# Attention chunks run into each other: q and k by zero-one products, a chunk's end inside the next chunk's steps and the first expert tiles, retention scores in pairs

## The chip, the cores and the metric

The kernel runs on one core of a Trainium2 chip. The metric is the device time of one execution in microseconds (us), lower is better. TensorE (PE, with its weight loads PEld), VectorE (DVE), ScalarE (ACT), GpSimd (POOL) and the DMA queues run in parallel, each in its own order, and meet at semaphores.

## The reference, cut to what matters

2048 tokens of width 128 (8 sequences of 256) pass through three sublayers: a feed-forward block (softmax attention of 16 heads of 8, then a mixture of 8 experts, two chosen for each token), a retention block of 8 heads, and the same feed-forward block with the same weights again.

```python
x = x + 0.5 * ffn(layernorm(x))      # round 0
x = x + retention(layernorm(x))
x = x + 0.5 * ffn(layernorm(x))      # round 1
# ffn: 16 heads of 8, full softmax over 256 keys, then top-2 of 8 experts
qkv = h @ w_qkv + b_qkv
scores = einsum('bqhd,bkhd->bhqk', q, k) / sqrt(8); attn = softmax(scores)
x = x + (attn @ v) @ w_o + b_o
logits = layernorm(x) @ gate_w + gate_b; top-2, softmax of the two
moe = sum over the two of relu(h @ W1[e] + b1[e]) @ W2[e] + b2[e]
# retention: 8 heads of 64, rotary q and k, causal decay instead of softmax
scores = einsum('bhtd,bhsd->bhts', q, k) * 64**-0.5 * decay
o = groupnorm(scores @ v); out = (o * silu(g)) @ Wo
```

Everything is computed in float32 (q and k as two fp32r parts whose sum is the float32 value).

## The kernel before, in words

**Order of the whole.** `run` gives every engine the same sequence: round 0 of the attention (`run_ffn`), its expert stage (`experts`), the retention (`start_ret`, `run_ret`), round 1 of the attention, its expert stage. The order within each engine is written by hand, in one class for each engine and stage (`PeFfn`, `DveFfn`, `ActFfn`, `PoolFfn`, and so on).

**Attention.** A round has four chunks of 512 tokens (two sequences each). A chunk has a beginning (head), eight steps and an end (turn).

- Head of a chunk: the normalized rows `z` are transposed (`head_t`, L1137), q and k are made by eight float32 products of 512 columns with weights laid out in strips of 32 rows, so that the product already has copies of the 8 rows of a head at the places at which the scores need the parts (`query_key`, L1157). ScalarE takes the high part of each (`hi`, L971) and VectorE packs the rest (`pack`, L614). The values are made by `value_rows` (L1162).
- A step `s` handles four heads of one sequence: `scores` (L1183, two calls of four 32-row products), the largest score of each row (`biggest`, L632, VectorE, two of 1.2 us), the maxima transposed (L1259) and added to q (`qm`, L657), `scores_t` (L1202), the exponentials on ScalarE (`grown`, L999, two of 1.0 us), the product with the values (`values`, L1223, 32-column products), the sums evacuated (`evac_out`, L979), transposed (`out_t`, L1233) and divided (`weigh`, L623 and L625).
- End of a chunk (`turn`): the last `out_t`; the merged heads transposed; the product with `wo` (L1299); residual and second norm on VectorE and GpSimd (L708 to L717); transposed again; the gate logits (L1311). The next chunk's eight q and k products, their `hi` and their `pack` stand between these. Steps of the next chunk begin when both are through.

**Queues around the steps.** VectorE's small work of a chunk (`stats`, `rows`, `residual`, `route`, `choose`) stands between the `biggest` calls of fixed steps. GpSimd computes the powers for the norms and issues the indirect DMAs (L496, one for each 128 rows) that scatter the tokens into expert order: those of the first half of a round, 16 of them, half in chunk 2 and half in chunk 3; those of the second half after `slots` in the expert stage, at tile 5.

**Expert stage.** 46 tiles of 128 tokens: a transpose (L1335), four products with W1 (L1343), relu on ScalarE (L1067), four with W2 (L1353), evacuation (L821), and a copy of the tile's weights into `ws` by VectorE (L812). The last chunk's `turn` has ended before tile 0.

**Retention.** One head of one sequence for each `u`: two score products with 64-row operands (L1436, L1437), decay, product with v, group norm, gate; projections of the next sequences are put in between by `PLAN`.

Of the kernel before, what the change touches and what calls it, by code (L numbers as in the profile page):

```python
# [9 lines left out]
F32 = mybir.dt.float32  # L10
F32R = mybir.dt.float32r
# [12 lines left out]
HA, DK = 16, 8  # L24
GA = 4
# [8 lines left out]
GNW, GNB, G1, L1B, G2, L2B, BV = 0, 8, 16, 17, 18, 19, 20  # L34
# [12 lines left out]
def constants(NT):  # L47
# [16 lines left out]
    mask = np.zeros((P, 2), np.float32)  # L64
    for j in range(4):
        mask[32 * j + 16:32 * j + 24, 0] = 1.0
        mask[32 * j + 8:32 * j + 16, 1] = 1.0
# [5 lines left out]
        "c_decay": dec.astype(np.float32).reshape(P, HR * 3 * P), "c_mask": mask,  # L73
# [4 lines left out]
def laid_out(w):  # L78

    def strips(v):  # L80

        v = v.reshape(-1, GA, 4, 1, DK)
        return np.concatenate([v, v, v, np.zeros_like(v)], 3).reshape(-1, GA * P)

# [3 lines left out]

    qkv, bias = w["L0_ffn_w_qkv"], w["L0_ffn_b_qkv"]
    bqk = np.stack([strips(bias[k * D:(k + 1) * D]).reshape(GA, P).T for k in range(2)], 1)  # L90
    bqk[AUG::32, 1, :] = 1.0
    bql = np.zeros_like(bqk)
    for j in range(4):
        for k, row in enumerate((32 * j + 16, 32 * j + 8)):
            bql[row:row + DK, k] = bqk[row:row + DK, k]
# [7 lines left out]
        "wqp": strips(qkv[:, 0:D]), "wkp": strips(qkv[:, D:2 * D]), "wv": qkv[:, 2 * D:], "bqk": bqk, "bql": bql,  # L103
        "vec": np.concatenate(gn + ln + [bias[2 * D:, None]], 1),
# [6 lines left out]
def build(nc, a, out):  # L111
# [6 lines left out]
    with ctx:  # L118
# [22 lines left out]
        mask = sb("mask", [P, 2])  # L141
# [11 lines left out]
        vaug = sb("vaug", [P, CT, HA, 32])  # L153
# [94 lines left out]
        bob = sg("bob", 0)  # L248
        f = {k: sg("f_" + k, v) for k, v in dict(
# [185 lines left out]
        class PoolFfn:  # L435
# [1053 lines left out]
```

## Time and profile before

| what | us |
| --- | --- |
| median of 3 runs (1181.45 to 1198.34) | 1182.2 |
| the profiled execution, its own time | 1183.35 |
| its span, first to last instruction | 1181.5 |
| PE busy / DVE busy / ACT busy / POOL busy in the span | 955.0 / 649.0 / 505.3 / 333.5 |
| mean granted TensorE clock, share of 2.4 GHz | 0.809 |

PE's busy time counts the modelled length of overlapping products, so that "busy" is not "at its peak". The chain of work that ended last gives 60% of the span to PE and 18% to DVE. TensorE's clock has two levels here, 2.4 GHz (1.00) and 1.2 GHz (0.50); a mean between them is a share of time at each.

### The profile page before, as it was taken

What the parts mean: (1) busy time and instruction counts of PE and PEld (TensorE: products, weight loads), DVE (VectorE), ACT (ScalarE), POOL (GpSimd) and SP (SyncE); (2) the same over time, 40 slices, a digit from 0 to 9 for tenths busy, and PEclk for the clock granted to TensorE, in tenths of its full rate; (3) what the DMA queues carried; (4) which work ended last, traced back from release to release, by engine and by line L of the source; (5) the groups of instructions that cost most, each with busy time, mean ns of one, the idle gap of its engine ahead of it and who ended that gap; (6) DMA issues with size and microseconds to landing.
All of it is one profiled execution on the core that took longest, in us unless ns stands there. A gap on an engine that the chain in (4) does not pass through costs nothing.

```text
span 1181.5 us, 17432 instructions
## 1 busy us (share of the span) xinstructions
PE 955.0 (81%) x5814; PEld 670.7 (57%) x5814; DVE 649.0 (55%) x1642; ACT 505.3 (43%) x1074; POOL 333.5 (28%) x450
## 2 busy tenths in 40 slices
PE   5988878796967776899999987898888889669590
PEld 2444444443867764677878765444444444559590
DVE  4666475544423433888788763646566453434262
ACT  3453433423545542455555544443443433336370
POOL 2010103030133133566666652010101220050505
PEclk9696877957879785899999988775878865878795
DMA  8400000010122221111111102100000000022222
GB/s 311 154 1 1 1 1 14 6 34 1 47 62 72 59 73 37 24 36 36 37 37 37 37 1 113 48 1 0 1 1 1 18 14 21 12 67 58 67 57 75
DMA packets 50904, 49.49 MB, mean 42 GB/s; under 512 B 7424, under 2 KB 43904, under 8 KB 50560
## 3 DMA queue, kind: packets, MB, share of 16 engines
q1 hardware_dynamic: 46720, 39.98, 11.5%
q0 software_dynamic: 4096, 8.40, 2.4%
q8 instruction: 48, 0.79, 0.3%
q14 instruction: 40, 0.33, 0.1%
HBM read 25.67 MB, written 14.29 MB: 34 GB/s over the span
## 4 chain that ended last, share of the span: by engine, by line
PE 60%; DVE 18%; issue 8%; another core or an unknown queue 6%; ACT 4%; POOL 3%; DMA 1%; DVEq 0%; POOLq 0%; ACTq 0%
PE ps L1223 12%; PE ps L1343 7%; PE ps L1353 7%; PE ps L1202 5%; PE ps L1183 4%; DVE msp L632 3%; PE ps L1157 3%; PE ps L1410 3%; PE ps L1259 3%; PE ps L1436 2%; PE ps L1424 2%; DVE swap L878 2%; PE ps L1233 2%; ACT hi L971 1%
## 5 line engine op out<-in xcount | busy, mean ns | idle before, releaser
L999 ACT ACTIVATE pt<-ps 128x1024 f32<-128x1024 f32 x128 | 131.0, 1024 | 229.4 <-PE ps L1202 216.6
L632 DVE TENSOR_REDUCE msp<-ps 128x4 f32<-128x1024 f32 x128 | 156.5, 1223 | 76.7 <-PE ps L1183 68.8
L1223 PE MATMUL ps<-pt,vaug 128*32 128x256 f32 x1024 | 186.5, 499 | 0.0
L1067 ACT ACTIVATE hid<-ps,ws 128x128 f32<-128x128 f32 x368 | 105.3, 370 | 76.3 <-PE ps L1343 55.0
L1343 PE MATMUL ps<-hTe,ws 128*128 128x128 f32 x736 | 110.9, 299 | 28.6 <-issue 13.9
L1353 PE MATMUL ps<-ws,hid 128*128 128x128 f32 x736 | 107.8, 294 | 23.1 <-ACT hid L1067 23.1
L1343 PEld LDWEIGHTS ps<-hTe,ws 128*128 128x128 f32 x736 | 100.5, 212 | 33.0 <-issue 19.4
L1353 PEld LDWEIGHTS ps<-ws,hid 128*128 128x128 f32 x736 | 98.7, 208 | 25.7 <-ACT hid L1067 25.6
L1223 PEld LDWEIGHTS ps<-pt,vaug 128*32 128x32 f32 x1024 | 61.3, 131 | 66.3 <-issue 47.6
L512 POOL DMA_INDIRECT rows<-os,sidx x64 | 62.8, 982 | 121.7 <-DMA os<-osb 101.7
L1202 PE MATMUL ps<-qm,kp 32*128 32x256 f32 x512 | 76.2, 381 | 23.2 <-ACT pt L999 12.0
L812 DVE COPY ws<-wpack 128x1156 f32 x92 | 70.6, 768 | 40.4 <-DVE osb L821 32.1
L821 DVE TENSOR_TENSOR osb<-ps,ws 128x128 f32<-128x128 f32 x92 | 26.7, 290 | 111.1 <-PE ps L1353 62.1
L1109 ACT ACTIVATE oh<-ps,ors 128x128 f32<-128x128 f32 x128 | 51.6, 455 | 79.2 <-DVE ors L919 77.9
L496 POOL DMA_INDIRECT xs<-rows,sidx x64 | 64.5, 1008 | 70.2 <-DVE sidx L797 51.0
L1183 PE MATMUL ps<-kp,qp 32*128 32x256 f32 x512 | 81.0, 404 | 0.1
L1202 PEld LDWEIGHTS ps<-qm,kp 32*128 32x128 f32 x512 | 53.5, 246 | 43.4 <-issue 26.7
L1183 PEld LDWEIGHTS ps<-kp,qp 32*128 32x128 f32 x512 | 49.9, 240 | 47.7 <-issue 35.3
L657 DVE TENSOR_TENSOR qm<-ps,qp 128x256 fp32r<-128x256 f32 x64 | 27.2, 425 | 75.5 <-PE ps L1259 67.1
L971 ACT ACTIVATE hi<-ps,bql,mask 128x512 fp32r<-128x512 f32 x64 | 48.8, 776 | 34.3 <-PE ps L1157 23.3
L1259 PE MATMUL ps<-ident,msp 128*128 128x128 f32 x128 | 36.0, 375 | 33.8 <-DVE o_tm L625 18.2
L470 POOL TENSOR_TENSOR xn<-xn,bo_bc 128x512 f32<-128x512 f32 x8 | 10.1, 1265 | 179.9 <-DVE xn L730 179.9
(152 smaller groups left out, 1735.1 us busy)
## 6 DMA issues: line engine op xcount, KB each, us to landing
wpack<-in_wmoe SPq DMA_DIRECT2D x2, 4112.0 KB, 14.6
xt<-xs SPq DMA_DIRECT2D x92, 64.0 KB
os<-osb SPq DMA_DIRECT2D x92, 64.0 KB
swap<-qr SPq DMA_DIRECT2D x32, 128.0 KB
swap<-kr SPq DMA_DIRECT2D x32, 128.0 KB
xs<-zrow SPq DMA_DIRECT2D x2, 1472.0 KB, 16.4
decay<-in_c_decay SPq DMA_DIRECT2D x1, 1536.0 KB, 9.9
rw_in<-in_rwvg SPq DMA_DIRECT2D x1, 1024.0 KB, 6.4
```

The lines of the kernel that those rows point to most:

```text
L496: e.indirect_dma_start(xs_d[g], bass.IndirectOffsetOnAxis(ap=sidx[:, g, k, i:i + 1], axis=0), rows[:, GT * g + i, :], None).then_inc(m["sc ...
L512: e.indirect_dma_start(rows[:, GT * k + i, :], None, os_d[g], bass.IndirectOffsetOnAxis(ap=sidx[:, g, k, i:i + 1], axis=0)).then_inc(gathe ...
L632: e.tensor_reduce(msp[:, s % 2, :, 64 * pr + AUG:64 * pr + AUG + 33:32].rearrange("p q j -> p j q"), ps[:, score_banks(2 * s + pr), :].rea ...
L812: e.tensor_copy(ws[:, k % 3, :].unsqueeze(1), wpack[:, bass.ds(x, 1), :]).then_inc(m["ws"].sem, 1)
L999: e.activation(pt[:, u % 2, :, :], ps[:, 2:4, :], ACT.Exp, scale=float(DK) ** -0.5).then_inc(f["pexp"].sem, 1)
L1067: e.activation(hid[:, t % 2, i, :], ps[:, t % 2, i * P:(i + 1) * P], ACT.Relu, bias=ws[:, k % 3, WB1 + i:WB1 + i + 1]).then_inc(m["hid"].s ...
L1183: last = e.matmul(bank[:, jj, q * SEQ:(q + 1) * SEQ], qp[j:j + 32, g, lo + q * P:lo + (q + 1) * P], kp[j:j + 32, g, lo:lo + SEQ], start=Tr ...
L1202: last = e.matmul(ps[:, 2 + jj, q * SEQ:(q + 1) * SEQ], kp[j:j + 32, g, lo + q * P:lo + (q + 1) * P], qm[j:j + 32, s % 2, :], start=True, ...
L1223: last = e.matmul(ps[32 * j:32 * j + 32, 4, 0:SEQ], vaug[:, 2 * bb + k, 4 * g + j, :], pt[:, u % 2, jj, k * SEQ:(k + 1) * SEQ], start=(k = ...
L1259: last = e.transpose(ps[:, 5, q * P:(q + 1) * P], msp[:, s % 2, q, :], ident[:])
L1343: last = e.matmul(ps[:, t % 2, i * P:(i + 1) * P], ws[:, k % 3, i * P:(i + 1) * P], hTe[:, t % 2, :], start=True, stop=True)
L1353: last = e.matmul(ps[:, 2 + t % 2, 0:D], hid[:, t % 2, i, :], ws[:, k % 3, WW2 + i * D:WW2 + (i + 1) * D], start=(i == 0), stop=(i == FT - 1))
```

## The change

Four parts.

1. **q and k by zero-one products.** `query_key` makes one product for q and one for k (512 columns, float32) instead of four each. ScalarE takes the high part (`high_part`), VectorE the rest (`low_part`), each once for q and once for k. `spread` then multiplies both parts with constant zero-one matrices `sel` (fp32r) that copy the rows to their strips: eight pairs of products of 512 columns, each followed by one evacuation (`strip`: ScalarE; in the first chunk of a round the four of k on VectorE). `sel` is built by GpSimd at the start of each round (`selections`: a memset and six copies).
2. **Chunks joined.** `turn` is gone. The head of chunk n+1 and the end of chunk n-1 are pieces at fixed steps of chunk n, one piece to a step, all through PSUM bank 5 that the maxima and `out_t` use too; TensorE waits in `extra_done` for the piece to be read before it goes on to `out_t`. The spread products stand at the ends of steps 3 to 6, two pairs each, in the score banks. `qp`, `kp`, `vaug`, `xn`, `mv`, `r1` and `r12` become double. The strips of `vaug` are 16 wide instead of 32 and each product reads 32 columns over two of them.
3. **The last chunk's end in the expert stage.** `last_chunk(n, t)` does one piece at the end of each of tiles 0 to 10: `out_t`, `merged`, `attended`, `rows2`, `head2`, `logits`, `choose`, `route`, `ranks`, `rank`, `slots`. The copies of the weights for tiles 0 to 2 move to the start of the expert stage, and all 16 scatters of the first half stand in chunk 3. The retention's first `stats` and `rows` move to tiles 36 and 40.
4. **Retention scores in pairs.** At each even `u` the products of heads u and u+1 are issued in turn, from rows 0 to 63 and 64 to 127.

```diff
-        QK_BANK = (6, 7, 2, 3)
-        HT_BANK, V_BANK = 0, 1
+        HT, Q, K, V = 0, 2, 4, 7
+        OT, X1P, H2T, LOGITS = 1, 3, 5, 6
+        AT = {piece: t for t, piece in enumerate(("out_t", "merged", "attended", "rows2", "head2", "logits", "choose", "route", "ranks", "rank", "slots"))}
+        SPREAD = {3: ((0, 0), (0, 1)), 4: ((0, 2), (0, 3)), 5: ((1, 0), (1, 1)), 6: ((1, 2), (1, 3))}
...
+            def spread(e, n, k, g, bank):
+                for part, src in enumerate((hi, low)):
+                    last = e.matmul(ps[:, bank, :], sel[:, k, part, g, :], src[:, k, :], start=(part == 0), stop=(part == 1))
+                last.then_inc(f["spread"].sem, 1)
...
+            def strip(e, n, i, k, g, bank):
+                e.wait_ge(f["spread"].sem, f["spread"](n, i + 1))
+                dst, done = ((qp, f["strip_q"]), (kp, f["strip_k"]))[k]
+                e.activation(dst[:, n % 2, g, :], ps[:, bank, :], ACT.Identity, bias=vec[:, BAUG + k:BAUG + k + 1]).then_inc(done.sem, 1)
...
         class PeFfn:
...
+            def steps(e, n):
+                new = None if closes(n) else n + 1
                 for s in range(8):
+                    ahead, behind = following(n, s), preceding(n, s)
+                    PeFfn.maxima_t(e, n, s)
+                    if new is not None and s - 1 in SPREAD:
+                        k, g = SPREAD[s - 1][1]
+                        evacuated = (f["strip_q"], f["strip_k"])[k]
+                        e.wait_ge(evacuated.sem, evacuated(new, g + 1))
+                    if ahead:
+                        PeFfn.scores(e, *ahead, 0)
                     PeFfn.scores_t(e, n, s, 0)
+                    PeFfn.extra(e, n, s)
+                    if behind:
+                        PeFfn.values(e, *behind, 1)
+                    if ahead:
+                        PeFfn.scores(e, *ahead, 1)
                     PeFfn.scores_t(e, n, s, 1)
+                    if new is not None and s in SPREAD:
+                        e.wait_ge(f["smax"].sem, f["smax"](ahead[0], 2 * ahead[1] + 1))
+                        for i, (k, g) in enumerate(SPREAD[s]):
+                            e.wait_ge(f["low"].sem, f["low"](new, k + 1))
+                            PeFfn.spread(e, new, k, g, i)
+                    PeFfn.extra_done(e, n, s)
+                    if behind:
+                        PeFfn.out_t(e, *behind)
                     PeFfn.values(e, n, s, 0)
...
         class DveFfn:
...
             def head(e, n):
...
+                DveFfn.low_part(e, n, 0, True)
+                DveFfn.low_part(e, n, 1, True)
+                for i, (k, g) in enumerate(FIRST_SPREAD):
+                    if k:
+                        e.wait_ge(f["spread"].sem, f["spread"](n, i + 1))
+                        e.tensor_scalar(kp[:, n % 2, g, :], ps[:, first_spread_bank(i), :], vec[:, BAUG + 1:BAUG + 2], None, ALU.add).then_inc(f["strip_k"].sem, 1)
...
+                DveFfn.stats(e, n + 1)
+                DveFfn.biggest(e, n, 0, 0)
+                DveFfn.biggest(e, n, 0, 1)
+                DveFfn.rows(e, n + 1)
...
         class PoolFfn:
...
+            def head(e, n):
...
+                PoolFfn.selections(e, n // NCH)
+                PoolFfn.pre(e, n + 1)
...
+            def steps(e, n):
...
+                if n % NCH < NCH - 2:
+                    PoolFfn.pre(e, n + 2)
+                if not opens(n):
+                    PoolFfn.rstd(e, n - 1)
+                if closes(n):
+                    PoolMoe.scatter(e, n // NCH, 0, 0)
+                    PoolMoe.scatter(e, n // NCH, 0, 1)
...
         class DveFfn:
...
+            def steps(e, n):
...
+                    if s == 0:
+                        DveFfn.residual(e, n)
+                    if s == 1 and n % NCH < NCH - 2:
+                        DveFfn.stats(e, n + 2)
+                    if s == 2 and n % NCH < NCH - 2:
+                        DveFfn.rows(e, n + 2)
+                    if s == X1P and old is not None:
+                        DveFfn.stats2(e, old)
+                    if s == X1P + 1 and old is not None:
+                        DveFfn.rows2(e, old)
...
         class PeRet:
...
                 def scores(u):
-                    wait_earlier(e, r["sc"], 2 * c, u - 1)
-                    e.matmul(ps[:, u % 2, 0:SEQ], qkr[1][j:j + DR, bb, hp, 0:P], qkr[0][j:j + DR, bb, hp, :], start=True, stop=True)
-                    e.matmul(ps[:, u % 2, SEQ:SEQ + P], qkr[1][j:j + DR, bb, hp, P:SEQ], qkr[0][j:j + DR, bb, hp, P:SEQ],
-                             start=True, stop=True).then_inc(r["scp"].sem, 1)
+                    wait_earlier(e, r["sc"], 2 * c, u)
+                    for lo, hi_, at in ((0, SEQ, 0), (P, SEQ, SEQ)):
+                        for k in range(2):
+                            j = DR * k
+                            last = e.matmul(ps[:, k, at:at + hi_ - lo], qkr[1][j:j + DR, bb, hp, lo:lo + P], qkr[0][j:j + DR, bb, hp, lo:hi_], start=True, stop=True)
+                            if at:
+                                last.then_inc(r["scp"].sem, 1)
```

## Rows read from the trace of the kernel before

**Rows 1.** Stretches: us, busy PE, PEld, DVE, ACT, POOL; granted clock; DMA share, GB/s

```profile
91.00:136.00 45.00, 40.35 (x246) 20.62 (x247) 27.09 (x70) 16.72 (x21) 4.28 (x8) 0.70 0.00 1
136.00:160.00 24.00, 19.12 (x98) 10.72 (x96) 12.74 (x30) 11.13 (x16) 1.20 (x2) 0.92 0.00 1
...
283.00:298.00 15.00, 6.75 (x31) 5.00 (x27) 6.23 (x20) 1.76 (x3) 1.23 (x2) 0.61 0.00 1
...
500.00:722.00 222.00, 201.26 (x1229) 167.34 (x1228) 170.31 (x473) 114.67 (x259) 138.81 (x209) 0.95 0.13 30
...
952.00:1008.00 56.00, 50.67 (x277) 24.92 (x276) 26.36 (x61) 19.14 (x24) 9.05 (x9) 0.60 0.06 19
```

**Rows 2.** Timeline (start, us, line), DVE, L657: chunks 0 and 3 begin, each round

```profile
26.61 0.42 DVE L657 TENSOR_TENSOR qm<-ps,qp 128x256 fp32r<-128x256 f32 x1 [0.60 <-PE ps L1259]
...
231.51 0.43 DVE L657 TENSOR_TENSOR qm<-ps,qp 128x256 fp32r<-128x256 f32 x1 [0.43 <-PE ps L1259]
...
741.46 0.42 DVE L657 TENSOR_TENSOR qm<-ps,qp 128x256 fp32r<-128x256 f32 x1 [0.78 <-PE ps L1259]
...
952.05 0.42 DVE L657 TENSOR_TENSOR qm<-ps,qp 128x256 fp32r<-128x256 f32 x1 [0.44 <-PE ps L1259]
```

**Rows 3.** Timeline, DVE, L657 at four following steps of chunk 1

```profile
104.69 0.42 DVE L657 TENSOR_TENSOR qm<-ps,qp 128x256 fp32r<-128x256 f32 x1 [0.89 <-PE ps L1259]
112.20 0.42 DVE L657 TENSOR_TENSOR qm<-ps,qp 128x256 fp32r<-128x256 f32 x1 [1.92 <-PE ps L1259]
116.94 0.42 DVE L657 TENSOR_TENSOR qm<-ps,qp 128x256 fp32r<-128x256 f32 x1 [0.59 <-PE ps L1259]
122.86 0.42 DVE L657 TENSOR_TENSOR qm<-ps,qp 128x256 fp32r<-128x256 f32 x1 [0.59 <-PE ps L1259]
```

**Rows 4.** Timeline, PE, pieces between chunks 1 and 2, clock 1.00

```profile
145.78 0.60 PE L1137 MATMUL ps<-ident,o_tm 128*128 128x128 f32 x4
...
147.08 1.15 PE L1299 MATMUL ps<-wo,oT 128*128 128x128 f32 x8
...
148.59 1.12 PE L1157 MATMUL ps<-hT,wkp 128*128 128x512 f32 x2
```

**Rows 5.** Timeline, PE, L1424: two fp32r products of 512 columns, clock 1.00

```profile
552.17 0.40 PE L1424 MATMUL ps<-rwl,zh 128*128 128x512 f32 x1
...
552.41 0.40 PE L1424 MATMUL ps<-rwh,zl 128*128 128x512 f32 x1
```

**Rows 6.** Costliest groups, by line: xcount | busy us, mean ns | idle before, releasers

```profile
L632 DVE TENSOR_REDUCE msp<-ps 128x4 f32<-128x1024 f32 x128 | 156.5, 1223 | 76.7 <-PE ps L1183 68.8
...
L971 ACT ACTIVATE hi<-ps,bql,mask 128x512 fp32r<-128x512 f32 x64 | 48.8, 776 | 34.3 <-PE ps L1157 23.3
```

**Rows 7.** Timeline, ACT, at the end of the eight scatters of chunk 2

```profile
210.03 0.78 ACT L956 ACTIVATE hT<-ps,vec 128x512 f32<-128x512 f32 x1 [4.26 <-remote]
```

**Rows 8.** The source line of the scatters, POOL: duration ns min/median/max

```profile
L496 POOL DMA_INDIRECT xs<-rows,sidx x64: 957/962/1517, 198.5 to 1061.5; - x64
```

**Rows 9.** The chain that ended last: start, us, what; first expert tile, each round

```profile
299.25 2.08 PE ps L1343 x8
...
1022.95 2.08 PE ps L1343 x8
```

**Rows 10.** Timeline, first norm: GpSimd's chain begins, VectorE's rows follow it

```profile
4.87 0.19 POOL L441 TENSOR_SCALAR ln_t<-mv 128x4 f32<-128x4 f32 x1 [1.27 <-DVE mv L591]
...
9.13 1.12 DVE L603 TENSOR_SCALAR z<-x_sb,mv,r 128x128 f32<-128x128 f32 x4 [4.55 <-POOL r L459]
```

**Rows 11.** Timeline, PE, retention: one head's score products and what follows

```profile
566.10 0.70 PE L1436 MATMUL ps<-qr,kr 64*128 64x256 f32 x2
...
566.63 0.38 PE L1437 MATMUL ps<-qr,kr 64*128 64x128 f32 x2
566.94 1.13 PE L1410 MATMUL ps<-zT,rw 128*128 128x256 f32 x4
```

More of the change, by code:

```diff
@@ new lines, in steps @@
+                    if ahead:
+                        DveFfn.biggest(e, *ahead, 0)
+                    if s == X1P and old is not None:
+                        DveFfn.attended(e, old)
+                    if s == Q and new is not None:
+                        DveFfn.low_part(e, new, 0)
+                    if s == K and new is not None:
+                        DveFfn.low_part(e, new, 1)
+                    if s == LOGITS and old is not None:
+                        DveFfn.logits(e, old)
@@ new lines, in steps @@
+                    if ahead:
+                        DveFfn.biggest(e, *ahead, 1)
+                    if behind:
+                        DveFfn.weigh(e, *behind)
+                    if closes(n) and s == 1:
+                        DveMoe.slots(e, n // NCH, 0)
+                    if s == 0:
[4 more added lines that the diff above has]
+                        DveFfn.rows(e, n + 2)
@@ new lines, in steps, with last_chunk @@
+                    if n == 0:
+                        DveFfn.split_low(e, s)
+            @staticmethod
+            def last_chunk(e, n, t):
+                if t == AT["out_t"]:
+                    DveFfn.weigh(e, n, 7)
+                if t == AT["attended"]:
+                    DveFfn.attended(e, n)
+                    DveFfn.stats2(e, n)
+                if t == AT["rows2"]:
+                    DveFfn.rows2(e, n)
+                if t == AT["logits"]:
+                    DveFfn.logits(e, n)
+                if t == AT["choose"]:
+                    DveFfn.choose(e, n)
+                if t == AT["route"]:
+                    DveFfn.route(e, n, n % NCH)
+                if t == AT["ranks"]:
+                    DveFfn.halved(e, n)
+                if t == AT["slots"]:
+                    DveMoe.slots(e, n // NCH, 1)
@@ L1008, in steps @@
+                    if old is not None:
+                        if s == OT:
+                            ActFfn.merged(e, old)
+                        if s == H2T:
+                            ActFfn.head2_t(e, old)
+                        if s == 7:
+                            ActFfn.weights(e, old)
+                    if closes(n) and s == 0:
                         ActMoe.ranks(e, n // NCH, 0)
-                    if c and s == 0:
-                        ActFfn.weights(e, n - 1)
-                    if ahead and s == 7:
-                        ActFfn.query_key(e, n + 1, 0)
+                    if behind:
+                        ActFfn.evac_out(e, *behind)
@@ L1013, in steps @@
                     grown(2 * s + 1)
-                    if ahead and s == 7:
-                        ActFfn.query_key(e, n + 1, 1)
+                    if new is not None:
+                        for i, (k, g) in enumerate(SPREAD.get(s, ())):
+                            ActFfn.strip(e, new, GA * k + g, k, g, i)
                     if n == 0:
@@ L1357, in experts @@
             def experts(e, rnd):
+                n = rnd * NCH + NCH - 1
+                PeFfn.values(e, n, 7, 1)
                 PeMoe.turned(e, rnd, 0)
@@ L1460, in steps @@
                 for u in steps:
-                    if on_way(u, before):
+                    if u % 2 == 0 and on_way(u, before):
                         scores(u)
```

653 lines of the change are left out of this document (335 added, 318 removed).

## The prediction

> **What bounds the kernel now.** I read the busy times by stretch first, then the timeline of one step and of one passage from chunk to chunk, then the chain that ended last, and last the costliest groups. PE is the engine to watch: it is busy in 40.35 of 45 us in the steps of chunk 1 and in 201 of 222 us of the retention, DVE in 27 and 170 [rows 1]. The reader is to see three things. First, a step costs 4.74 us when TensorE has its full clock (112.20 to 116.94) and 7.51 us when it has half (104.69 to 112.20), and 5.92 us at the full clock when a VectorE insert stands ahead of the maxima [rows 3]. Second, the steps of chunk 1 have a mean clock of 0.70 (six tenths of their time at half), the passage after it, which is full of 128-row products, 0.92 [rows 1]. Third, chunk 0's first step to chunk 3's first step takes 231.51 - 26.61 = 204.9 us in round 0 and 952.05 - 741.46 = 210.6 us in round 1 [rows 2]; with 24 steps of 4.74 it would be 114. The rest is the slow clock and three passages. Chunk 3 and what follows it take 299.25 - 231.51 = 67.7 us to the first expert tile, and 1022.95 - 952.05 = 70.9 in round 1 [rows 2, 9]; the last 15 us of the 67.7 have PE busy in 6.75 [rows 1].
>
> **The passages (parts 1 and 2).** They are removed; their work becomes pieces in steps. Prices at the full clock: four transposes 0.60, eight 128-column products 1.15, a float32 product of 512 columns 1.12 [rows 4]; an fp32r product of 512 columns 552.41 - 552.17 = 0.24 [rows 5], 16 of them 3.84. Pieces of the new chunk: one transpose group 0.60, q and k 2.24, values 1.15, spread 3.84, together 7.83, in three chunks of a round 23.5. Pieces of the old chunk: transposes 0.60 twice, product with `wo` 1.15, logits 1.15 (same form, eight instructions), together 3.5, in chunks 1 and 2 7.0. So 30.5 us of PE at the full clock and at most twice that, 61, at half.
>
> What hides the rest: a strip is one ScalarE instruction of the form of L971, 0.78 [rows 6]; two in a step lie beside `out_t`, values and the maxima on PE. If that cover were gone, 0.78 times 8 a chunk would show. VectorE loses eight packs and gets two low parts. Its inserts (residual, `stats`, `rows`, `stats2`, `rows2`) now stand after `weigh`, ahead of the next qm, for which PE's `scores_t` waits: 5.92 - 4.74 = 1.18 each [rows 3]. There are 11 in three chunks; four stand in steps that the spread lengthens. I take seven, 8.3 us.
>
> Three chunks at the full clock: 24 x 4.74 = 113.8, + 30.5 + 8.3 = 152.6. At half: 24 x 7.51 = 180.2, + 61 = 241.2. With a share s of the time at half, T = 152.6 / (1 - 0.367 s). Which s? The trace has no step with such pieces. Its nearest rows are the plain step (clock 0.70, s = 0.6; with its passage, 45 us at 0.70 and 24 at 0.92, s = 0.45) and the passage (0.92, s = 0.16) [rows 1]. The new step has some 1.2 us of 128-row products in 6, so it is a mixture, and densely busy; I take s = 0.2, T = 164.7. Against before: -40.2 and -45.9, **-86.1**. Bounds: s = 0 gives -110.3, s = 0.45 gives -50 (T = 182.8).
>
> **Chunk 3 and its end (part 3).** Out go the 15 us [rows 1]. In come 3 us (last values, first transpose and products), the old-chunk pieces and the 9 rank products, 4.6 at full clock, up to 9.2 at half, 7 taken since chunk 3 of round 1 has 0.60 [rows 1]; in the expert tiles the same end pieces, 0.4 + 3.5, and some 2 us of PE waiting for VectorE, which also copies weights there, 6 in all. GpSimd's scatters: before, eight stood in chunk 2, at whose end ScalarE began a transposed evacuation 4.26 us late without any engine holding it up [rows 7]; now all 16 are in chunk 3, so a second such stall lands there, +4.3. Sum 3 + 7 + 6 + 4.3 - 15 = +5.3 a round, **+10.6**. The scatters are queued on GpSimd behind `rstd` (step 3's `stats2`), and the loads of tile 0 on the SP queue behind all 16: 16 x (0.96 + about 0.3) = 20 us [rows 8] after step 4 starts, so they end before chunk 3 does at 6 us a step and about with it at 5. Bounds of the term: 0 and +20.
>
> **Beginning of a round.** Q, k and values, then low parts, eight spreads through three banks: about as long as eight products and packs. But VectorE now does `biggest` twice and then `rows(n+1)`, which waits for GpSimd's chain (9.13 - 4.87 = 4.26) and takes 1.12 [rows 10]; the first qm is queued behind it and PE behind qm. Of 5.4 us two `biggest` of 1.22 cover 2.4 [rows 6]: +2.9 twice, **+5.8**. The memset and six copies for `sel` lie on GpSimd beside PE's first products; uncovered they would be 4 us. Bounds 0 and +14.
>
> **Retention (part 4).** A head's scores hold PE for 566.94 - 566.10 = 0.84 us [rows 11]. The first L1436 pair takes 0.70 and the L1437 pair 0.38: the second instruction of a pair starts 0.3 after the first, longer than its own stream, as a load of weights into the same rows would make it. In the new order two instructions of one head still follow each other, then two of the other: I count 1.28 for two heads against 1.68, 0.2 x 64 = 12.8 us, and as PE is the bound in about three quarters of the stretch, **-10**. Bounds 0 and 0.42 x 64 = -27. The Trainium skill (TensorE: Matmul & The Clock Gate, "Part 3: Packing small matmuls — row/col tiling") has tiles in different row groups run concurrently, with a span hardly longer than that of one. By that page's rule the pair would cost one head's time, and the sum would be 17 us lower, at 1084; my rows cannot show it, as before no two heads alternate. The retention's first norm inside the expert tiles gives **-1**, because GpSimd's cosine work stays behind 16 gathers.
>
> **Sum.** -86.1 + 10.6 + 5.8 - 10 - 1 = -80.7. From the profiled execution's 1183.35 that is 1102.6; the median of the runs is 1.15 lower, so 1101.
>
> **Rivals.**
> 1. *The clock stays as it was* (s = 0.45). For: the slow level covers most of a plain step's time although PE is busy 40 of 45 us [rows 1]. Against: the passages rise to 0.92. -50 in place of -86.1: 1137.
> 2. *The clock stays up everywhere* (s = 0): 1101 - 24 = 1077; with pairs at -27, 1060. For: PE has no empty stretch of microseconds left between chunks, while before it had (clock 0.61 where PE is busy 6.75 of 15) [rows 1]. The Trainium skill (same page, "Part 1: The HAM clock gate") says that the lower clock is the default and that activity lifts it.
> 3. *Slower: the wait in `extra_done` takes the passages' place.* A round has 25 pieces (4, 8, 8, 5), 50 in all, each through bank 5, and PE stands until ScalarE and, for q and k, VectorE have read it; all that follows on PE (`out_t`, values, next maxima) is behind. It decides from 80.7 / 50 = 1.6 us each; at 2.5 us the time is 1101 + 125 = 1226. Against: `values` and two score calls, about 2 us, stand between piece and wait, and an evacuation of 0.78 [rows 6] with its low part fits.
> 4. *Little comes out.* The late scatters hold up the expert tiles: if the first tile waits 20 us a round beyond chunk 3, behind loads queued on all 16, +40 (and the sum -41); with s = 0.45 too, -5: 1141 to 1177. For: GpSimd's order has one more thing ahead of them. Against: 20 us fit in four steps.
>
> **Chances.** Forecast (s 0.1 to 0.3, 1085 to 1120) 0.5; rival 1 0.2; rival 2 0.15; rival 4 0.1; rival 3 0.05. The range takes in rivals 1 and 2: 1050 (s = 0 and the full gain of the pairs, and a little of the terms above at their low ends) to 1148 (s = 0.45, pairs at 0). The forecast's own range is 1080 to 1125. A measurement of this kernel tells about 2%, 24 us, from no change. Faster by more: 0.86; within: 0.08; slower: 0.06.
>
> **What would show it.** The first qm of chunk 3 about 165 us after that of chunk 0 (before 205 and 211); steps near 5.9 us at the full clock; granted clock of chunks 0 to 2 about 0.9; no PE gap over 2 us at a chunk's border; two stalls of ScalarE near 4 us in chunk 3; the first qm of a round 3 us later; the retention's score slot 1.3 us for two heads. I am wrong if the clock in chunks 0 to 2 is 0.75 or lower, if PE waits over a microsecond behind the pieces, or if tile 0's rows are awaited.

## The result, and the profile after

| | before | changed |
| --- | --- | --- |
| median of 10 runs each, us | 1186.4 (1180.9 to 1198.3) | 1054.0 (1046.8 to 1058.7) |
| ratio, 95% interval | | 0.886 [0.882, 0.891] |
| profiled execution: its span, us | 1181.5 | 1047.2 |
| PE / DVE / ACT / POOL busy, us | 955.0 / 649.0 / 505.3 / 333.5 | 827.0 / 623.7 / 500.0 / 342.7 |
| mean granted TensorE clock | 0.809 | 0.884 |

The forecast was 1101, with a range of its own of 1080 to 1125; the median is 47 us below it, and the recorded range 1050 to 1148 holds it by 4 us, at its low end. The ratios leave out the slowest executions of a kernel, which for the kernel before have mostly a lower granted clock (1163.8 us at 0.811, 1200.7 at 0.781 in one comparison), so that a ratio can differ from the quotient of the two medians shown. The stages below come from one profile of each kernel.

The stretches of the changed kernel, in the columns of [rows 1]: chunks 0, 1 and 2 of round 0, chunk 3 to the first expert tile, the same four of round 1, and the retention.

```profile
31.00:83.00 52.00, 48.65 (x308) 26.50 (x310) 32.82 (x67) 28.87 (x43) 4.33 (x8) 0.81 0.21 65
83.00:132.00 49.00, 45.36 (x344) 26.41 (x344) 34.67 (x92) 27.81 (x39) 5.50 (x10) 1.00 0.00 1
132.00:181.00 49.00, 46.08 (x348) 26.79 (x348) 33.53 (x85) 27.81 (x39) 2.49 (x3) 1.00 0.01 1
181.00:245.00 64.00, 49.73 (x330) 27.63 (x328) 32.47 (x92) 21.32 (x30) 18.69 (x19) 0.76 0.08 24
673.00:719.00 46.00, 42.55 (x306) 23.96 (x306) 30.20 (x58) 26.42 (x35) 4.29 (x8) 0.94 0.00 1
719.00:769.00 50.00, 46.05 (x349) 26.89 (x348) 35.22 (x94) 27.80 (x39) 5.48 (x10) 1.00 0.00 1
769.00:819.00 50.00, 47.21 (x348) 27.45 (x344) 33.20 (x82) 28.02 (x39) 2.49 (x3) 0.97 0.00 1
819.00:885.00 66.00, 47.27 (x330) 26.24 (x328) 31.74 (x90) 21.56 (x30) 18.01 (x19) 0.79 0.08 23
410.00:656.00 246.00, 206.19 (x1400) 174.45 (x1401) 198.57 (x546) 128.26 (x290) 159.70 (x240) 0.93 0.14 31
```

In chunks 1 and 2 the clock column says 1.00 or nearly so, where the plain steps before had 0.70 [rows 1]; chunk 0 has 0.81 and 0.94, chunk 3 0.76 and 0.79. A step is timed from here on by the start of VectorE's `qm` instruction, of which each step has one (the expectations below call it the step's first VectorE insert). At the beginnings of chunks 0 and 3, in the timeline (this answers [rows 2]):

```profile
31.30 0.42 DVE L732 TENSOR_TENSOR qm<-ps,qp 128x256 fp32r<-128x256 f32 x1
...
180.93 0.42 DVE L732 TENSOR_TENSOR qm<-ps,qp 128x256 fp32r<-128x256 f32 x1
...
673.35 0.41 DVE L732 TENSOR_TENSOR qm<-ps,qp 128x256 fp32r<-128x256 f32 x1
...
818.86 0.42 DVE L732 TENSOR_TENSOR qm<-ps,qp 128x256 fp32r<-128x256 f32 x1
```

And the first expert tile of each round, PE's timeline (this answers [rows 9]):

```profile
245.30 1.16 PE L1495 MATMUL ps<-hTe,ws 128*128 128x128 f32 x8 [0.34 <-ACT hTe L1145]
...
885.32 1.13 PE L1495 MATMUL ps<-hTe,ws 128*128 128x128 f32 x8 [0.63 <-DVE ws L875]
```

From these and the like points of both timelines, the two spans differ so:

| stage | before | after | difference | forecast |
| --- | --- | --- | --- | --- |
| chunks 0 to 2 | 204.9, 210.6 | 149.6, 145.5 | -55.3, -65.1 | -40.2, -45.9 |
| chunk 3 to the first tile | 67.7, 70.9 | 64.4, 66.5 | -3.4, -4.4 | |
| expert tiles | 128.4, 158.6 | 134.6, 161.9 | +6.2, +3.3 | +10.6 for this row and the one above, both rounds |
| start, and the beginning of round 1 | 26.6, 13.8 | 31.3, 17.1 | +4.7, +3.3 | +5.8 |
| last tile to the first retention score | 32.7 | 30.0 | -2.7 | -1 |
| retention to the next round's transposes | 267.3 | 246.4 | -20.9 | -10 |
| sum | | | -134.3 | -80.7 |

Where a step follows a step inside chunks 0 to 2 (42 of them in both rounds), the intervals between the `qm` instructions add up to 272.0 us before and 260.1 after; the six intervals over a chunk's border to 143.5 before (23.9 each) and 35.0 after (5.8 each). So the passages from chunk to chunk give 108.5 of the 120.4 us, and the steps that took in all their work are even 12 us shorter in sum.

### The profile page after: what moved, and what is told of

It is laid out like the page before. It is cut to its first block, busy times and chain, and to the rows that moved or that the text cites. A ratio compares the mean times of both kernels' runs of the same rounds, so it can differ in the third digit from the quotient of the medians.

```text
span 1047.2 us, 17531 instructions
## 1 busy us (share of the span) xinstructions
PE 827.0 (79%) x5846; PEld 612.9 (59%) x5846; DVE 623.7 (60%) x1602; ACT 500.0 (48%) x1082; POOL 342.7 (33%) x464
## 4 chain that ended last, share of the span: by engine, by line
PE 50%; DVE 23%; issue 9%; POOL 6%; another core or an unknown queue 6%; ACT 4%; DVEq 1%; DMA 1%; POOLq 0%; ACTq 0%
PE ps L1314 8%; PE ps L1495 7%; PE ps L1505 7%; PE ps L1294 4%; DVE msp L674 3%; PE ps L1252 3%; POOL rows L547 3%; PE ps L1563 3%; PE ps L1278 3%; DVE qm L732 2%; PE ps L1240 2%; DVE swap L942 2%; PE ps L1591 1%; DVE sg L954 1%
## 5 line engine op out<-in xcount | busy, mean ns | idle before, releaser
L1314 PE MATMUL ps<-pt,vaug 128*32 128x256 f32 x1024 | 148.5, 416 | 0.0
L1495 PEld LDWEIGHTS ps<-hTe,ws 128*128 128x128 f32 x736 | 97.2, 206 | 37.5 <-issue 31.1
L875 DVE COPY ws<-wpack 128x1156 f32 x92 | 70.9, 771 | 40.1 <-DVE osb L884 32.7
L1294 PE MATMUL ps<-qm,kp 32*128 32x256 f32 x512 | 61.8, 317 | 37.6 <-DVE qm L732 34.0
L884 DVE TENSOR_TENSOR osb<-ps,ws 128x128 f32<-128x128 f32 x92 | 26.6, 290 | 105.4 <-PE ps L1505 59.1
L1314 PEld LDWEIGHTS ps<-pt,vaug 128*32 128x32 f32 x1024 | 53.7, 115 | 56.7 <-issue 26.6
L1294 PEld LDWEIGHTS ps<-qm,kp 32*128 32x128 f32 x512 | 43.7, 199 | 50.8 <-issue 46.7
L1278 PE MATMUL ps<-kp,qp 32*128 32x256 f32 x512 | 66.7, 344 | 2.0 <-DVE kp L714 2.0
L1145 ACT ACTIVATE hTe<-ps,vec 128x128 f32<-128x128 f32 x92 | 43.0, 469 | 45.9 <-PE ps L1487 20.9
L1278 PEld LDWEIGHTS ps<-kp,qp 32*128 32x128 f32 x512 | 39.8, 194 | 41.5 <-issue 37.0
L595 POOL TENSOR_TENSOR yT<-on,sg 128x256 f32<-128x256 f32 x64 | 50.5, 789 | 2.1 <-ACT on L1205 2.1
L588 POOL TENSOR_TENSOR ors<-ors,mhalf 128x2 f32<-128x2 f32 x64 | 44.6, 697 | 11.8 <-POOL ors L585 11.8
```

The lines of the kernel that those rows point to most:

```text
L875: e.tensor_copy(ws[:, k % 3, :].unsqueeze(1), wpack[:, bass.ds(x, 1), :]).then_inc(m["ws"].sem, 1)
L1278: last = e.matmul(bank[:, jj, q * SEQ:(q + 1) * SEQ], qp[j:j + 32, n % 2, g, lo + q * P:lo + (q + 1) * P], kp[j:j + 32, n % 2, g, lo:lo + ...
L1294: last = e.matmul(ps[:, 2 + jj, q * SEQ:(q + 1) * SEQ], kp[j:j + 32, n % 2, g, lo + q * P:lo + (q + 1) * P], qm[j:j + 32, s % 2, :], start ...
L1314: last = e.matmul(ps[32 * j:32 * j + 32, 4, 0:SEQ], vaug[:, n % 2, at:at + 32], pt[:, u % 2, jj, k * SEQ:(k + 1) * SEQ], start=(k == 0), s ...
L1495: last = e.matmul(ps[:, t % 2, i * P:(i + 1) * P], ws[:, k % 3, i * P:(i + 1) * P], hTe[:, t % 2, :], start=True, stop=True)
```

## The experiments

Twelve kernels, in three groups of four that shared a chip and the runs of the kernel before. Only the last group has the changed kernel itself among its four. Its median is 1054.0 us in the result and 1042.1 there, so where a time of the first two groups is set beside 1054, a difference under about 12 us tells nothing, and the stretches of the profiles decide.

### The retention pairs alone, and the change without them

`b_pairs` is the kernel before with the paired scores, `a_nopairs` the changed kernel with `scores(u)` of before. The edit of `b_pairs`, cut:

```diff
-                    if on_way(u, before):
+                    if u % 2 == 0 and on_way(u, before):
                         scores(u)
...
-                    wait_earlier(e, r["sc"], 2 * c, u - 1)
-                    e.matmul(ps[:, u % 2, 0:SEQ], qkr[1][j:j + DR, bb, hp, 0:P], qkr[0][j:j + DR, bb, hp, :], start=True, stop=True)
-                    e.matmul(ps[:, u % 2, SEQ:SEQ + P], qkr[1][j:j + DR, bb, hp, P:SEQ], qkr[0][j:j + DR, bb, hp, P:SEQ],
-                             start=True, stop=True).then_inc(r["scp"].sem, 1)
+                    wait_earlier(e, r["sc"], 2 * c, u)
+                    for lo, hi_, at in ((0, SEQ, 0), (P, SEQ, SEQ)):
+                        for k in range(2):
+                            j = DR * k
+                            last = e.matmul(ps[:, k, at:at + hi_ - lo], qkr[1][j:j + DR, bb, hp, lo:lo + P], qkr[0][j:j + DR, bb, hp, lo:hi_], start=True, stop=True)
...
```

> The kernel before with one edit: the retention scores of two heads are issued in alternation on the two 64-row halves. Theory (two heads take one head's time): the 267.3 us from the first score product to the last head shrink by 18 to 24, the time falls to about 1163 (ratio 0.98), and a pair of heads takes about 0.85 us in its slot. The step of the prediction (1.28 us for two heads) gives -10, about 1176. Rival (the retention time of the changed kernel fell through its earlier, differently placed start and a higher clock, not through the pairs): under 5 us, ratio above 0.995.

> The changed kernel with the retention scores head by head again. Theory: 18 to 24 us come back, 1072 to 1078 against 1054. The step of the prediction: 10 us, 1064. Rival (the pairs are worth nothing): 1054 within 4.

`b_pairs`: 1166.6 us (1154.5 to 1194.9, 11 runs) beside 1182.3; ratio 0.997 [0.989, 1.005], which alone decides nothing. `a_nopairs`: 1065.3 (1063.8 to 1067.0); ratio to before 0.916 [0.910, 0.921]. As a whole time this is 11 us over 1054, which is what the prediction's step had given (1064), and not the 1072 to 1078 of the theory. The retention stretch tells more than the whole, since it does not hang on the attention's clock. One line each of before, `b_pairs` and `a_nopairs`, columns as above:

```profile
460.00:728.00 268.00, 241.51 (x1405) 199.93 (x1406) 196.57 (x548) 129.19 (x290) 155.92 (x233) 0.91 0.12 29
```

```profile
479.00:726.00 247.00, 209.07 (x1403) 176.99 (x1404) 199.06 (x547) 127.78 (x290) 155.69 (x233) 0.92 0.13 31
```

```profile
403.00:671.00 268.00, 241.68 (x1405) 199.87 (x1406) 196.35 (x547) 129.20 (x290) 159.90 (x240) 0.91 0.12 29
```

Both ways the pairs are worth 21 us (267.3 to 246.8 in the kernel before, 268.0 to 246.4 in the changed one) at a clock of 0.91 to 0.93, and PE is what changed: 241.5 and 241.7 us busy without the pairs, 209.1 and 206.2 with them, DVE 2 us more with them. The slot itself, in PE's timeline of the changed kernel:

```profile
490.85 0.92 PE L1591 MATMUL ps<-qr,kr 64*128 64x256 f32 x8 [0.35 <-DVE sc L966]
491.70 0.50 PE L1577 MATMUL ps<-rwh,zh 128*128 128x512 f32 x1
```

491.70 - 490.85 = 0.85 us for two heads, where one head took 0.84 [rows 11]; the median of all such slots is 0.85 in both kernels. The rival "the gain is that of an earlier start" falls, and so does the step of 1.28 us.

### Unused full-array products in the steps of the kernel before

`b_fill1` has this edit, `b_fill3` the same with `range(3)`:

```diff
                     PeFfn.scores_t(e, n, s, 1)
+                    for _ in range(1):
+                        e.matmul(ps[:, 5, SEQ:2 * SEQ], ident[:], wqp[:, 0:2, :, :, :].rearrange("p g j a k -> p (g j a k)"), start=True, stop=True)
```

> The kernel before with one more float32 product of all 128 rows and columns, 256 columns wide, in each of the 64 attention steps; its result goes to the free half of a PSUM bank and is used by nobody. Clock theory (full-array products between the 32-row and 32-column ones raise TensorE's granted clock): TensorE does 0.43 us more work a step at full clock, 27 us in all, but the granted clock of the steps rises from 0.77 to 0.9 or more; a step falls from about 6.1 to 5.2 to 5.6 us, and the time falls by 20 to 50, to about 1150. Rival (the clock has other causes; the gain of the change is removed empty time and removed TensorE work alone): the clock stays below 0.8 and the time grows by 27 to 55, to 1210 to 1240.

> The same with three such products a step (1.28 us at full clock, about what the changed kernel has of full-array pieces a step). Clock theory: the clock of the steps is 0.95 or more, a step takes 6.0 to 6.2 us, as long as now, although 82 us of products are added: 1170 to 1200. Rival: clock below 0.8, 1270 to 1340.

`b_fill1`: 1167.6 us (1163.0 to 1175.4, 10 runs) beside 1182.3, ratio 0.999 [0.994, 1.004]. `b_fill3`: 1187.3 (1184.4 to 1191.5), ratio 1.020 [1.014, 1.026]. Neither rival time (1210 to 1240, 1270 to 1340) is near. The steps of chunk 1, `b_fill1` first, then `b_fill3`; the kernel before has 45 us at clock 0.70 there [rows 1]:

```profile
93.00:133.00 40.00, 35.47 (x262) 19.78 (x262) 27.41 (x70) 16.79 (x21) 4.27 (x8) 0.91 0.00 1
```

```profile
97.00:140.00 43.00, 40.62 (x285) 24.83 (x284) 27.24 (x69) 16.68 (x21) 4.28 (x8) 0.92 0.00 1
```

By the `qm` instructions the seven steps take 44.5 us before, 39.3 with one product more and 43.2 with three. Over the 42 steps of chunks 0 to 2 the sums are 272.0 without, 263.1 with one and 276.8 with three. The clock's half of the theory holds (0.70 to 0.91 and 0.92, a little under the 0.95 that I had written for the second), and the whole comes out smaller than its 20 to 50 us, because the passages and chunk 3 did not gain: the six border intervals grew from 143.5 to 151.2 and 152.9. The timeline of `qm` in `b_fill3` shows one thing more:

```profile
110.81 0.42 DVE L657 TENSOR_TENSOR qm<-ps,qp 128x256 fp32r<-128x256 f32 x1 [0.68 <-PE ps L1259]
116.67 0.42 DVE L657 TENSOR_TENSOR qm<-ps,qp 128x256 fp32r<-128x256 f32 x1 [0.90 <-PE ps L1259]
122.51 0.42 DVE L657 TENSOR_TENSOR qm<-ps,qp 128x256 fp32r<-128x256 f32 x1 [0.90 <-PE ps L1259]
128.44 0.42 DVE L657 TENSOR_TENSOR qm<-ps,qp 128x256 fp32r<-128x256 f32 x1 [0.59 <-PE ps L1259]
134.29 0.42 DVE L657 TENSOR_TENSOR qm<-ps,qp 128x256 fp32r<-128x256 f32 x1 [0.69 <-PE ps L1259]
```

All four intervals are 5.84 to 5.93, whether or not small work of VectorE stands ahead of the maxima in the step. The plain step of 4.74 [rows 3] has grown by 1.1, the step with such work (5.92 [rows 3]) not at all: PE's products lie in the time in which it waited for VectorE. The waits of PE agree. In the kernel before, in 91 to 136 us, two of them were (total, times, longest):

```profile
PE ps L1259 <- DVE o_tm L625: 2.8, 3, 1.4
PE ps L1259 <- DVE msp L632: 1.9, 1, 1.9
```

In `b_fill3`, in 97 to 140 us, neither is left. Its three products have this length in PE's timeline:

```profile
113.48 1.56 PE L1275 MATMUL ps<-wqp,ident 128*128 128x256 f32 x6
```

### The slow steps of chunk 3

In the changed kernel chunk 3 has 9.9 and 13.7 us in steps 5 and 6 of round 0, 19.7 and 9.3 in round 1, against 5 to 6.7 for most steps elsewhere. The `qm` of steps 5, 6 and 7 in round 0, and of step 6 in round 1:

```profile
213.71 0.42 DVE L732 TENSOR_TENSOR qm<-ps,qp 128x256 fp32r<-128x256 f32 x1
223.61 0.42 DVE L732 TENSOR_TENSOR qm<-ps,qp 128x256 fp32r<-128x256 f32 x1 [3.25 <-remote]
237.35 0.42 DVE L732 TENSOR_TENSOR qm<-ps,qp 128x256 fp32r<-128x256 f32 x1 [0.77 <-PE ps L1260]
...
870.14 0.42 DVE L732 TENSOR_TENSOR qm<-ps,qp 128x256 fp32r<-128x256 f32 x1 [6.75 <-remote]
```

ScalarE's timeline in round 0, and GpSimd's first and last scatter:

```profile
219.26 1.02 ACT L1086 ACTIVATE pt<-ps 128x1024 f32<-128x1024 f32 x1 [2.46 <-remote]
226.52 1.02 ACT L1086 ACTIVATE pt<-ps 128x1024 f32<-128x1024 f32 x1 [6.24 <-remote]
233.65 0.38 ACT L1046 ACTIVATE ou<-ps 128x256 f32<-128x256 f32 x1 [6.10 <-remote]
```

```profile
210.54 1.22 POOL L531 DMA_INDIRECT xs<-rows,sidx  x1 [0.20 <-issue]
...
230.36 0.96 POOL L531 DMA_INDIRECT xs<-rows,sidx  x1 [0.30 <-issue]
```

"remote" is idle time whose end the trace puts down to nothing on this core; all such stalls of the chunk lie in or just behind the 20.8 us in which GpSimd issues its 16 scatters. The same holds for the whole trace: ScalarE and VectorE have 28 such stalls over 1 us, and all of them overlap a row of GpSimd's indirect DMAs or begin within 0.4 us of its end, though these rows take only about 160 of the 1047 us. Sixteen of the 28 lie outside chunk 3, in the expert stages and up to the retention's start, beside the second scatters and beside the gathers that bring the experts' rows back (GpSimd's first and last gather of one row, and VectorE behind it):

```profile
320.57 1.48 POOL L547 DMA_INDIRECT rows<-os,sidx  x1 [19.21 <-DMA os<-osb]
...
340.63 0.94 POOL L547 DMA_INDIRECT rows<-os,sidx  x1 [0.30 <-issue]
343.97 0.29 DVE L884 TENSOR_TENSOR osb<-ps,ws 128x128 f32<-128x128 f32 x1 [11.31 <-remote]
```

No kernel here cuts those rows up. Three kernels move the first scatters. `a_late` waits for step 7:

```diff
                 if closes(n):
+                    e.wait_ge(f["mTp"].sem, f["mTp"](n, 8))
                     PoolMoe.scatter(e, n // NCH, 0, 0)
```

> The changed kernel with group 0's 16 scatters issued by GpSimd once step 7 of chunk 3 has begun, not from step 4 on. Theory (the slow steps 5 and 6 of chunk 3, 9.9 and 13.7 us in round 0, 29 us together in round 1 against 6 us for such a step elsewhere, are engines held up while GpSimd's burst of indirect transfers runs): step 7's first VectorE insert comes 10 to 17 us earlier a round, about 44 us after chunk 3's first; tile 0 then waits for the scatters (16 at 1.26 us and their landing), so chunk 3 to the first tile stays at 64 to 72 us and the time within 10 us of 1054. Rival (the slow steps come from the work of those steps, the pieces of chunk 2's end or the low clock): the steps stay at 10 to 14 us, and the whole grows by 20 a round or more, to 1090 and over.

1071.0 us (1054.6 to 1072.9, 4 runs). Steps 5 and 6 now take 5.3 and 6.3, in round 1 5.3 and 7.2, so the slow steps go where the scatters go; step 7's `qm` comes 45.9 and 46.8 us after the chunk's first instead of 56.4 and 60.6. As forecast, tile 0 then waits: chunk 3 to the first tile takes 70.2 and 71.9. The whole was 17 us over 1054, not within 10: 11.2 us are that stage's growth, and chunks 4 and 5 of this execution took 102.0 us instead of 95.5, at a clock of 0.81 in chunk 4 instead of 0.94.

`a_spaced` was to issue three scatters in each of the steps 2 to 7:

> The changed kernel with the same 16 scatters issued three in each of the steps 2 to 7 of chunk 3 instead of in one row. If the engines are held up only while transfers queue up behind each other, the excess of 12 to 17 us a round falls to under 5 and the time to 1030 to 1045. If each scatter costs the same wherever it is, the excess is spread over six steps, of 8 us and more each, and the time stays at 1050 to 1060.

1047.9 us (1042.4 to 1053.4); ratio to before 0.880 [0.874, 0.886]. It did not test this: GpSimd came to the scatters only after its short chain for chunk 2's end, in step 4, and then issued 15 of the 16 in one row from 207.78 on (in round 1 a row of 12, then 3). The slow steps stayed (9.8 and 12.3; 14.1 and 9.3). `a_spread` has some of them ahead of that chain:

```diff
+                def some(lo, hi_):
...
+                if closes(n):
...
+                    e.wait_ge(m["sidx"].sem, m["sidx"](n // NCH * NG, 1))
+                    some(0, 4)
+                    e.wait_ge(f["mTp"].sem, f["mTp"](n, 4))
+                    some(4, 7)
                 if not opens(n):
                     PoolFfn.rstd(e, n - 1)
                 if closes(n):
-                    PoolMoe.scatter(e, n // NCH, 0, 0)
-                    PoolMoe.scatter(e, n // NCH, 0, 1)
+                    for s, lo in ((5, 7), (6, 10), (7, 13)):
+                        e.wait_ge(f["mTp"].sem, f["mTp"](n, s + 1))
+                        some(lo, lo + 3)
```

> The changed kernel itself, so that the three below are read beside it on the same chip: 1046 to 1059 as before.

> The changed kernel with group 0's scatters really apart (the version meant to space them put 15 of 16 in a row after all, since GpSimd stood ahead of them until step 4): four once the slots are known, three in step 3, then GpSimd's short chain for chunk 2, then three in each of steps 5, 6 and 7. If it is the row of 16 that holds the engines up, the steps 5 and 6 fall from 9.9 and 13.7 us to 5.3 to 7, as with the late scatters, no other step grows by over 2 us, and the time falls by 10 to 25. If every scatter costs its part wherever it is, the eight steps of chunk 3 add up to the same 56 to 61 us from first to last VectorE insert.

The changed kernel gave 1042.1 us (1035.1 to 1047.6) in this comparison, `a_spread` 1024.4 (1016.6 to 1025.5); ratios to before 0.891 [0.882, 0.900] and 0.874 [0.866, 0.882]. The gain of 18 us is within the forecast 10 to 25, and no run of the one reaches a run of the other. Chunk 3 to the first tile, both rounds, of the changed kernel and then of `a_spread`:

```profile
178.00:241.00 63.00, 48.12 (x333) 26.98 (x333) 32.77 (x96) 21.60 (x31) 18.48 (x19) 0.81 0.08 25
813.00:877.00 64.00, 46.09 (x332) 26.03 (x330) 32.24 (x93) 21.60 (x31) 17.95 (x19) 0.84 0.08 24
```

```profile
178.00:231.00 53.00, 45.10 (x331) 26.01 (x330) 33.09 (x94) 21.43 (x30) 18.29 (x19) 0.90 0.08 25
810.00:865.00 55.00, 49.09 (x333) 27.48 (x332) 32.94 (x94) 21.81 (x31) 18.17 (x19) 0.81 0.08 25
```

The same instructions, the same 16 scatters, 9.4 and 9.2 us less. The `qm` instructions of `a_spread` at steps 4 to 7 are 5.05, 5.31 and 6.28 us apart, and no engine has a "remote" stall in chunk 3:

```profile
207.36 0.39 DVE L745 TENSOR_TENSOR qm<-ps,qp 128x256 fp32r<-128x256 f32 x1
212.41 0.42 DVE L745 TENSOR_TENSOR qm<-ps,qp 128x256 fp32r<-128x256 f32 x1
217.72 0.42 DVE L745 TENSOR_TENSOR qm<-ps,qp 128x256 fp32r<-128x256 f32 x1
224.00 0.42 DVE L745 TENSOR_TENSOR qm<-ps,qp 128x256 fp32r<-128x256 f32 x1
```

So the stalls come with a long row, not with each scatter: seven nearly in a row (193.26 to 201.53) and groups of three cost nothing here. No run shows at what length they begin, and 16 is not needed: the kernel before had them beside rows of eight, 4.26 us at the end of chunk 2 [rows 7] and this one in its chunk 3:

```profile
256.44 1.02 ACT L999 ACTIVATE pt<-ps 128x1024 f32<-128x1024 f32 x1 [6.19 <-remote]
```

### The chunk's end ahead of the tiles, and unused products in chunk 3

`a_endfirst` runs all of `last_chunk` on each engine before tile 0 (TensorE's part is shown), and GpSimd's second scatters wait for tile 0's transposes. This puts more ahead of the tiles than the kernel before had there, since its `route`, ranks and `slots` stood beside tiles 0 to 5:

```diff
                 PeFfn.values(e, n, 7, 1)
+                for t in range(TILES):
+                    PeFfn.last_chunk(e, n, t)
                 PeMoe.turned(e, rnd, 0)
...
-                    PeFfn.last_chunk(e, n, t)
```

> The changed kernel with the whole end of chunk 3 (result transposes to slots of group 1) ahead of expert tile 0, one part undone. By the stages of the two profiles, putting it inside the tiles cost 5 us in the tiles and took the 12 to 20 us of the end from in front of them: undone, chunk 3 to the first tile grows by 18 to 26 us a round, the expert tiles shrink by 3 to 6, and the time is 1080 to 1095. Rival (the end runs beside waits that are there anyway, for the scatters and for the expert weights): 1054 to 1062.

1074.0 us (1068.5 to 1087.4), ratio 0.900 [0.894, 0.906], below the 1080 to 1095 that I had written. Chunk 3 to the first tile takes 88.0 and 89.4 us, 23.6 and 22.9 more than in the changed kernel; the tiles take 11.8 and 10.0 less, not the 3 to 6 that I had written. Net 25 us for both rounds: the part is worth that against an end wholly in front. The 11.8 and 10.0 us are no measure of the 6 that the prediction put on the tiles, since `route`, ranks and `slots` moved too.

`a_fillend` puts two unused products in each step of chunk 3 of the changed kernel:

```diff
                     PeFfn.extra_done(e, n, s)
+                    if new is None:
+                        for _ in range(2):
+                            e.matmul(ps[:, 5, SEQ:2 * SEQ], ident[:], wqk[:].rearrange("p k o -> p (k o)"), start=True, stop=True)
```

> The changed kernel with two unused float32 products of 128 rows and columns, 256 columns wide, in each of the 8 steps of chunk 3, where the next chunk's pieces are missing and the granted clock is 0.76 and 0.79. Clock theory: the clock of the stretch rises to 0.85 or more and pays for the 6.8 us of products a round; time within 8 us of 1054, and the steps 1 to 4 no longer than now. Rival (the clock is not led by such products): clock unchanged, 14 to 28 us more, 1068 to 1082.

1068.5 us (1062.4 to 1073.3), ratio 0.898 [0.892, 0.904]: the low edge of the rival's time, and here the clock theory as I had applied it misses. The first five steps and the stalled ones of round 0, as stretches of this kernel:

```profile
178.60:215.40 36.80, 34.12 (x240) 21.11 (x241) 23.20 (x57) 12.95 (x18) 6.29 (x7) 0.91 0.02 6
215.00:246.00 31.00, 18.79 (x105) 11.10 (x104) 8.20 (x26) 7.09 (x11) 12.66 (x13) 0.67 0.15 45
```

and of the changed kernel:

```profile
181.00:214.00 33.00, 28.99 (x214) 16.65 (x212) 21.86 (x56) 12.86 (x17) 5.33 (x6) 0.90 0.02 5
214.00:237.00 23.00, 13.38 (x80) 7.74 (x80) 8.13 (x26) 5.33 (x7) 13.36 (x14) 0.65 0.20 61
```

The mean of 0.76 hid two parts (in round 1 they are 0.95 and 0.60 in the changed kernel). In the first five steps the clock was at 0.90 already (the old chunk's pieces stand there) and the products only lengthened them; the low clock belonged to the stalled steps, where PE is busy in 13 of 23 us, and 0.67 is no better than 0.65.

### The wait at a round's beginning, and both edits together

`a_stats` moves `DveFfn.stats(e, n + 1)` in `head` ahead of the two `low_part` calls; `a_best` has this and the scatters of `a_spread`.

> The changed kernel with the statistics of chunk 1 (and 5) ahead of the low parts in the round's beginning, so that GpSimd's chain, which now starts 13 us after it is free, is done when VectorE wants its result. Theory: the 2.2 us wait ahead of the rows and with it the 2.4 us of TensorE idle time go, 2 to 3 us a round, ratio to the changed kernel 0.995. Rival (the four statistics, 2.8 us in front of the low parts, only move the wait to TensorE's first spreads): no change, within 1 us.

> Both edits together: if both theories hold, 1020 to 1040; otherwise the better of the two.

`a_stats`: 1038.4 us (1033.2 to 1041.0), ratio to before 0.887 [0.880, 0.895]; `a_best`: 1016.8 (1011.3 to 1022.8), 0.869 [0.861, 0.878]. The rows of chunk 1's norm, first in the changed kernel, then in `a_stats`:

```profile
672.32 1.11 DVE L639 TENSOR_SCALAR z<-x_sb,mv,r 128x128 f32<-128x128 f32 x4 [2.23 <-POOL r L487]
```

```profile
660.63 1.11 DVE L639 TENSOR_SCALAR z<-x_sb,mv,r 128x128 f32<-128x128 f32 x4
```

The wait is gone; the first `qm` of the program comes at 28.40 instead of 31.17, the beginning of round 1 takes 14.3 instead of 17.1: 2.8 us each. The whole moved by 3.7 in the medians, less than the intervals can confirm. `a_best` lies under every run of the changed kernel, but its runs overlap those of `a_spread`. Its chunk 3 takes 56.4 and 53.5 us to the first tile, with "remote" stalls of up to 2.7 and 3.3 us back in it, just behind or beside the group of seven, which here came in one row; the one of round 0:

```profile
200.87 0.38 ACT L1061 ACTIVATE ou<-ps 128x256 f32<-128x256 f32 x1 [2.73 <-remote]
```

So even these smaller groups are not free in every placing.

## Why the prediction was right in direction, and 54 us short in its sum

The two profiled executions differ by 134.3 us where the sum had 80.7; that is the 54 us that are divided here. That the recorded range holds the result is in part luck. Its low end was made of the clock (s = 0) and the full gain of the pairs; of the 54 us these two give 24, and the largest single miss, the 21 us of the next paragraph, had no bound of its own in the prediction.

**Chunks 0 to 2: -120.4 for -86.1, 34 of the 54 us.** That the passages go and the clock rises was right. Two sizes were off. The share s at half clock was taken as 0.2; the clock columns give 0.13 in round 0 and 0.06 in round 1, and the formula then gives 160.3 and 155.9 instead of 164.7 twice: 13 us of the 34. The other 21 are the full-clock time itself, 152.6 forecast, where even with the clock not quite up 149.6 and 145.5 were measured. The step that failed there is the addition 113.8 + 30.5 + 8.3: `b_fill3` shows that pieces on PE and VectorE's small work (the prediction's inserts) lie beside each other in a step rather than behind each other, and that three products whose modelled length is 1.56 us lengthen a plain step by 1.1. How the 21 us divide between these two was not tried.

**Retention pairs: -20.9 for -10.** The step that failed is the count of 1.28 us for two heads. I had read the 0.3 us between two instructions of one head as a cost that alternation keeps by half; it goes entirely, 0.85 us for two. By the rule of the Trainium skill (TensorE: Matmul & The Clock Gate, "Part 3: Packing small matmuls — row/col tiling") tiles in different row groups run concurrently, which had stood as the lower bound; the trace agrees. Of the bound of 27 us, 21 come out.

**Chunk 3 and its end: +1.7 for +10.6.** The seven steps of chunk 3, from `qm` to `qm`, took 46.9 and 51.2 us before and 56.4 and 60.6 after: +9.5 and +9.4, where the forecast had +7 for the pieces and +4.3 for the scatters. The sum is near; its parts are two errors against each other. In `a_spread`, which has every piece but no stall, the seven steps take 45.9 and 46.8. Against that the row of 16 scatters costs 10.5 and 13.8 us; the step that failed is the reading of one more stall of 4.3, since several of up to 6.24 and 6.75 us follow each other. And with the pieces in it the chunk is 1.0 and 4.4 us shorter than before. That is a net figure and not the price of the pieces: before, this chunk had stalls of its own beside its eight scatters, and its steps had a clock of 0.64 and 0.57, `a_spread` 0.89 and 0.85. What the pieces cost by themselves was not tried. What follows step 7's `qm` went from 20.8 and 19.7 to 8.0 and 5.9 us, the -15 + 3 as written, and the tiles grew by 6.2 and 3.3, against 6 as written.

**Beginning of a round: +8.0 for +5.8.** The mechanism is the one named, the rows behind GpSimd's chain; `a_stats` takes 2.8 a round out, of 4.7 and 3.3; the rest is open. **Retention start: -2.7 for -1.** Not followed further.

**The rivals.** Number 2 (clock up everywhere, 1077, with the pairs in full 1060), given 0.15, is nearest to what happened, except in chunk 0 of round 0 (clock 0.81) and in chunk 3. Number 1 and number 4 did not come about. Number 3, waits behind the pieces, has no trace: in the 98 us of chunks 1 and 2 of round 0 PE's waits are these two alone (the waits view, engine PE; total, times, longest).

```profile
PE ps L1294 <- DVE qm L732: 5.0, 16, 0.6
PE ps L1260 <- DVE o_tm L667: 1.5, 8, 0.2
```

## What to carry to other kernels

Where narrow products leave TensorE at half clock, wide products put between them can be free or better; price them from the length of a step, not by adding their own lengths, and look at the clock of short stretches first, since a mean hides which part has room. Alternate 64-row products between the two halves of the array wherever two of them are at hand. And don't issue indirect scatters in one long row while other engines have work: cut the row into groups that follow the steps, and look in the trace whether stalls are left.

## What the hardware showed unexpectedly

- Beside a row of 16 indirect scatters (0.96 us each, 1.26 apart) ScalarE and VectorE stop for up to 6.24 and 6.75 us at a time in chunk 3 of the changed kernel, beside a row of 16 gathers VectorE for 11.31. Three together, or seven in 9 us, did so nowhere in `a_spread`; seven in one row did in `a_best`, for up to 2.73 and 3.29 us. Why is open: the trace names no releaser, and no run here separates the transfers from the instructions that wait.
- An unused float32 product in each of 64 steps left the kernel no slower, ratio 0.999 [0.994, 1.004], with the clock of chunk 1's steps at 0.91 instead of 0.70.
